# Ranking in two parts, maxima copied out of their bank, and a rearranged setup in an attention and expert kernel

### What does this kernel compute?

```python
qkv = x @ Wqkv + bqkv                       # H = 16 heads of 16
scores = stack([einsum('bhnd,bhnd->bhn', q, shift(k, delta)) for delta in OFFSETS]) * scale
alpha = softmax(where(n < delta, -inf, scores + pos_bias))
flat = sum over offsets of alpha * shift(v, delta)
x = layernorm(x + (flat * sigmoid(x @ Wgate + bgate)) @ Wout + bout)
logits = relu(x @ rw1 + rb1) @ rw2 + rb2
vals, ids = top_k(logits, 2);  probs = softmax(vals)
pos = cumsum(one_hot(ids)) - 1              # the rank of a token in its expert
keep = pos < 1024;  slot = (ids, clip(pos))
eo = relu(disp @ ew1 + eb1) @ ew2 + eb2     # disp: the kept tokens by slot
x = layernorm(x + sum over the two of eo[slot] * probs * keep)
```

### What does the change do?

- The maxima: both halves of the bank are copied to SBUF (m_farT, mT), the bank is given back after the copies, and the minimum is taken in place on the copy; a semaphore of its own (m_ready) lets SyncE store the result.
- The ranking's second step is cut in two: "c" does only what reads the bank, and "d", the rest, stands in slot 9.
- Setup: the bias of queries and keys is no longer regrouped through memory but loaded broadcast, multiplied by the identity and summed on VectorE. Four loads of rb2 become one. The table of positions is built before the weights' splits, the near offsets with one reversed copy for each vector in place of one for each offset, and its load is issued by ScalarE. GpSimd sets one of the two key buffers. The first batch waits for the stored vectors and the biases where it uses them, not at the end of setup.
- Clearing: 2 of the 8 pieces are cleared in setup in place of 6, three in slot 7 of the iteration before the first batch's and three more in slots 9, 11 and 13 of the next.

```diff
--- before.py
+++ after.py
@@ -50,7 +50,8 @@
 
 GP_BANKS, ST_BANKS = 3, 3
 CLEARINGS = 8
-CLEARED_IN_SETUP = 6
+CLEARED_IN_SETUP = 2
+CLEAR_AT = {(-1, 7): (2, 3, 4), (0, 9): (5,), (0, 11): (6,), (0, 13): (7,)}
 
 
 
@@ -59,7 +60,7 @@
     3: [("rank", "l"), ("proj", "vg1")], 4: [("outp", "t")], 5: [("rank", "c")],
     6: [("outp", "w"), ("maxp", "near0")],
     7: [("outp", "y"), ("maxp", "near1")], 8: [("maxp", "near2"), ("maxp", "near3")],
-    9: [("maxp", "far0")], 10: [("maxp", "far1"), ("rout", "t"), ("split", "x")],
+    9: [("maxp", "far0"), ("rank", "d")], 10: [("maxp", "far1"), ("rout", "t"), ("split", "x")],
     11: [("maxp", "t"), ("rout", "h0"), ("rank", "s0"), ("rank", "s1")],
     12: [("rout", "h1"), ("gate0", "den0"), ("gate0", "inv0")], 13: [("rout", "h2"), ("rank", "s2"), ("rank", "s3")], 14: [("rout", "h3")], 15: [("feat", "x")],
 }
@@ -226,7 +227,6 @@
     v_dram = [dram(f"v_dram{i}", (BLOCK + N, H * VW), F16) for i in range(2)]
     o_dram = dram("o_dram", (N, H * OW), FP32)
     qk_dram = [dram(f"qk_dram{i}", (2, 2, 2, P, N), F16) for i in range(2)]
-    bqk_dram = dram("bqk_dram", (4, P), FP32)
     m_dram = [dram(f"m_dram{i}", (H, N), F16) for i in range(2)]
     xln = dram("xln", (TOK + SPARE, D), FP32)
     disp = dram("disp", (SLOTS, ROW // 2), U32)
@@ -297,7 +297,7 @@
         eg = [sb(f"eg{i}", [P, TILES * H, HD], FP32) for i in range(2)]
         m_near = sb("m_near", [P, TILES, 2, PAIRS], F16)
         m_far = sb("m_far", [P, TILES, 2, PAIRS], F16)
-        m_nearT = sb("m_nearT", [H, N], F16)
+        m_farT = sb("m_farT", [H, N], F16)
         mT = sb("mT", [H, N], F16)
         p32 = sb("p32", [P, 4, 512], FP32)
         p16 = sb("p16", [P, 4, 2, 512], F16)
@@ -340,6 +340,7 @@
         o = [pb(f"o{i}", [P, 512], FP32) for i in range(2)]
 
         x_loaded, cleared = sem("x_loaded"), sem("cleared")
+        biases_in, vectors_stored = sem("biases_in"), sem("vectors_stored")
         setup(nc, g, locals())
 
 
@@ -353,7 +354,7 @@
         qk_hi, qk_split, qk_hi_stored, qk_lo_stored = sem("qk_hi"), sem("qk_split"), sem("qk_hi_stored"), sem("qk_lo_stored")
         hi_in, rest_in = [sem(f"hi_in{i}") for i in range(2)], [sem(f"rest_in{i}") for i in range(2)]
         v_hi, v_split, eg_ready = sem("v_hi"), sem("v_split"), sem("eg_ready")
-        m_copied, m_stored = sem("m_copied"), sem("m_stored")
+        m_copied, m_ready, m_stored = sem("m_copied"), sem("m_ready"), sem("m_stored")
         m_in = [sem(f"m_in{i}") for i in range(2)]
         exp_ready, pv_done = sem("exp_ready"), sem("pv_done")
         plo_dve, plo_pool = sem("plo_dve"), sem("plo_pool")
@@ -425,6 +426,8 @@
 
                     wait(sp, pv_done, n.at(UNIT_PAIRS))
                     sp.wait_ge(v_stored, n.at(16, 16))
+                    if n.i is None and n.c == 0:
+                        sp.wait_ge(pad_in, 32)
                     for u in range(2):
                         half = PAIRS * VW
                         src = bass.AP(v_dram[n.par].tensor, half * u, [[2 * half, 2 * BLOCK], [2 * half * BLOCK, N // BLOCK], [1, half]])
@@ -483,7 +486,7 @@
             def maxp(n, part):
                 if part != "t":
                     return
-                drained(sp, n, "maxp", "t", 0)
+                sp.wait_ge(m_ready, n.at(1, 1))
                 sync.dma_start(m_dram[n.par], mT[:, :]).then_inc(m_stored, 16)
                 sp.wait_ge(m_stored, n.at(16, 16))
                 for e in range(2):
@@ -526,8 +529,8 @@
 
             for i in range(2):
                 sync.dma_start(v_dram[i][0:BLOCK, :], v_near_flat[0:BLOCK, 0:H * VW]).then_inc(pad_in, 16)
-            sp.wait_ge(pad_in, 32)
             sync.dma_start(xln[TOK:TOK + SPARE, :], g["x_rows"][0:SPARE, :]).then_inc(spare_in, 16)
+            sp.wait_ge(vectors_stored, 64)
             load_tables()
             load_x(Batch(None, 1))
             run_iterations(sync, "sp", head, dict(proj=proj, maxp=maxp, outp=outp))
@@ -812,10 +815,10 @@
                         weights(*pair_at(it, k, EXP_AT[e]), e)
                 if pair_at(it, k, EVAC_AT) and pair_at(it, k, EVAC_AT)[1] < FAR_PAIRS:
                     evacuate_far(*pair_at(it, k, EVAC_AT))
-                if it.i is None and it.c == -1 and k == H - 1:
+                if it.i is None and (it.c, k) in CLEAR_AT:
 
                     act.wait_ge(rest_in[0], 64)
-                    for c in range(CLEARED_IN_SETUP, CLEARINGS):
+                    for c in CLEAR_AT[it.c, k]:
                         clear_slots(nc.scalar, disp, y16[0], c).then_inc(cleared, 16)
 
             def transposed(n, stage, used):
@@ -892,6 +895,8 @@
                         if ht == 0:
 
                             act.wait_ge(qk_split, n.at(4, 12) if n.i is not None else min(n.at(4, 12), 4 * B))
+                        if ht == 0 and n.i is None and n.c == 0:
+                            act.wait_ge(biases_in, 80)
                         if ht == 0 and (n.i is not None or n.c > 0):
                             full(act, n.shift(-1), "rank", "l", 0)
                         nc.scalar.activation(hid16[:, 0, ht, :], bank[:, :], ACT.Relu, bias=br1[:, ht:ht + 1], scale=1.0 / WS)
@@ -970,12 +975,12 @@
                     bank = full(dve, n, "maxp", "t", 0)
                     wait(dve, m_stored, n.at(16))
                     view = bank[0:H, :].bitcast(F16)
-                    nc.vector.tensor_copy(m_nearT[:, :], view[:, 0:N]).then_inc(m_copied, 1)
+                    nc.vector.tensor_copy(m_farT[:, :], view[:, N:2 * N]).then_inc(m_copied, 1)
+                    gp_done(nc.vector.tensor_copy(mT[:, :], view[:, 0:N]), n, "maxp", "t", 0)
                     dve.wait_ge(m_copied, n.at(1, 1))
-
-                    gp_done(nc.vector.tensor_tensor(mT[:, :].rearrange("h (a r) -> h r a", r=FAR_STEP),
-                                                    view[:, N:2 * N].rearrange("h (r a) -> h r a", r=FAR_STEP),
-                                                    m_nearT[:, :].rearrange("h (a r) -> h r a", r=FAR_STEP), ALU.min), n, "maxp", "t", 0)
+                    drained(dve, n, "maxp", "t", 0)
+                    by_class = mT[:, :].rearrange("h (a r) -> h r a", r=FAR_STEP)
+                    nc.vector.tensor_tensor(by_class, by_class, m_farT[:, :].rearrange("h (r a) -> h r a", r=FAR_STEP), ALU.min).then_inc(m_ready, 1)
                     return
                 for e in range(2):
                     bank = full(dve, n, "maxp", part, e)
@@ -1043,15 +1048,18 @@
 
                     bank = full(dve, n, "rank", "c", 0)
 
+                    nc.vector.tensor_tensor(rpos[:, :, :], bank[:, 0:E * TILES].rearrange("q (t e) -> q t e", t=TILES),
+                                            taken[:, :].unsqueeze(1).to_broadcast([P, TILES, E]), ALU.add).then_inc(r_step, 1)
+                    dve.wait_ge(r_step, n.at(RS, 6))
+                    gp_done(nc.vector.tensor_tensor(taken[:, :], bank[:, E * TILES:E * (TILES + 1)], taken[:, :], ALU.add), n, "rank", "c", 0)
+                elif part == "d":
+
                     dve.wait_ge(rexp_ready, n.at(1, 1))
                     nc.vector.tensor_scalar(rdiff[:, :], rexp[:, :], 1.0, None, ALU.add).then_inc(w_step, 1)
-                    nc.vector.tensor_tensor(rpos[:, :, :], bank[:, 0:E * TILES].rearrange("q (t e) -> q t e", t=TILES),
-                                            taken[:, :].unsqueeze(1).to_broadcast([P, TILES, E]), ALU.add).then_inc(r_step, 1)
+                    dve.wait_ge(r_step, n.at(RS, 6))
+                    nc.vector.tensor_scalar(rover[:, :, :], rpos[:, :, :], float(CAP), DROPPED, ALU.is_ge, ALU.mult).then_inc(r_step, 1)
                     dve.wait_ge(w_step, n.at(2, 1))
                     nc.vector.reciprocal(rprob[:, :, 0], rdiff[:, :]).then_inc(w_step, 1)
-                    dve.wait_ge(r_step, n.at(RS, 6))
-                    nc.vector.tensor_scalar(rover[:, :, :], rpos[:, :, :], float(CAP), DROPPED, ALU.is_ge, ALU.mult).then_inc(r_step, 1)
-                    gp_done(nc.vector.tensor_tensor(taken[:, :], bank[:, E * TILES:E * (TILES + 1)], taken[:, :], ALU.add), n, "rank", "c", 0)
                     dve.wait_ge(w_step, n.at(2, 2))
                     nc.vector.tensor_tensor(rprob[:, :, 1], rexp[:, :], rprob[:, :, 0], ALU.mult).then_inc(rprob_ready, 1)
                     dve.wait_ge(r_step, n.at(RS, 7))
@@ -1070,6 +1078,7 @@
             rprob_ready = sem("rprob_ready")
 
             dve.wait_ge(tables_in, 256)
+            dve.wait_ge(biases_in, 80)
             for e in range(2):
                 nc.vector.memset(near_bias0[STACK * e:STACK * e + BLOCK, :, :, 0:BLOCK], NEG16)
                 nc.vector.memset(near_bias0[STACK * e + BLOCK:STACK * (e + 1), :, :, 0:BLOCK], 0.0)
@@ -1096,6 +1105,8 @@
                 if part == "t":
 
                     pool.wait_ge(xres_loaded, n.at(16, 16))
+                    if n.i is None and n.c == 0:
+                        pool.wait_ge(biases_in, 80)
```

(59 more changed lines are left out.)

### What did one profiled run look like?

One profiled execution on the slowest core, in us unless ns is written; L12 is line 12 of the kernel. 1 busy time (PEld: TensorE's weight loads), 2 busy tenths in 40 slices (PEclk: granted clock), 3 DMA queues, 4 the chain that ended last, 5 costly groups with the idle time before them and its releaser, 6 DMA issues. The chain is left out here.

```text
span 1826.2 us, 69624 instructions
## 1 busy us (share of the span) xinstructions
PE 1369.5 (75%) x31232; PEld 872.2 (48%) x31232; DVE 965.3 (53%) x2122; ACT 903.4 (49%) x1552; POOL 696.3 (38%) x652
## 2 busy tenths in 40 slices
PE   0566697877878787787878778687653999999960
PEld 0234454544445454554545455454431566676640
DVE  3215365565547566565566556565462555555425
ACT  2243373544636454464655537364442766555526
POOL 2231243443526344363544436352342123222245
PEclk9766686877869787787877779686576999999985
DMA  9463352534335263443625334252203344444239
GB/s 214 95 179 91 103 115 83 148 90 119 91 96 139 76 151 76 108 95 86 138 80 133 72 103 103 85 125 65 60 16 87 111 96 94 107 110 96 36 35 368
DMA packets 195696, 195.14 MB, mean 107 GB/s; under 512 B 62847, under 2 KB 179663, under 8 KB 192160
## 3 DMA queue, kind: packets, MB, share of 16 engines
q1 hardware_dynamic: 177872, 167.18, 34.8%
q0 software_dynamic: 15360, 15.10, 5.3%
q10 hardware_dynamic: 2176, 8.52, 1.9%
HBM read 115.37 MB, written 86.25 MB: 110 GB/s over the span
## 5 line engine op out<-in xcount | busy, mean ns | idle before, releaser
L404 POOL TENSOR_TENSOR p<-p 128x512 f16<-128x512 f32 x96 | 131.0, 1365 | 285.9 <-ACT p L807 285.8
L827 ACT COPY featT<-gp 128x1024 f16<-128x1024 f16 x96 | 92.7, 1015 | 253.3 <-PE gp L552 253.2
L559 PE MATMUL gp<-featT,wr 128*128 128x512 f16 x768 | 196.1, 414 | 22.1 <-DVE mT L976 16.9
L1124 POOL DMA_INDIRECT disp<-y,sidx x128 | 176.4, 1378 | 52.3 <-issue 37.8
L404 DVE TENSOR_TENSOR p<-p 128x512 f16<-128x512 f32 x96 | 83.6, 871 | 204.9 <-ACT p L807 204.7
L1402 POOL DMA_INDIRECT xln<-y,place x64 | 103.5, 1617 | 220.6 <-DVE y L1544 202.1
L1440 PE MATMUL up<-rowsT,w 128*128 128x512 f16 x768 | 172.3, 385 | 9.2 <-DVE w L1517 5.4
L1454 PE MATMUL dn<-w,h 128*128 128x256 f16 x1536 | 170.1, 273 | 0.0
L806 ACT ACTIVATE p<-st 128x512 f16<-128x512 f32 x192 | 116.3, 606 | 87.6 <-PE st L584 43.3
L1454 PEld LDWEIGHTS dn<-w,h 128*128 128x128 f16 x1536 | 149.7, 98 | 17.3
L1501 ACT ACTIVATE h<-up,b 128x512 f16<-128x512 f32 x128 | 88.2, 689 | 130.1 <-PE up L1440 71.8
(11 more groups left out here) (174 smaller groups left out, 2700.8 us busy)
## 6 DMA issues: line engine op xcount, KB each, us to landing
v_near<-v_dram SPq DMA_DIRECT2D x32, 528.0 KB, 7.8
qk_dram<-qk SPq DMA_DIRECT2D x64, 256.0 KB, 3.4
o_dram<-o_far SPq DMA_DIRECT2D x64, 136.0 KB, 3.3
o_back<-o_dram SPq DMA_DIRECT2D x16, 544.0 KB, 3.9
v_dram<-vs SPq DMA_DIRECT2D x16, 528.0 KB, 3.3
v_far<-v_dram SPq DMA_DIRECT2D x64, 132.0 KB
disp<-y ACTq DMA_DIRECT2D x8, 1040.0 KB, 23.1
rows<-disp SPq DMA_DIRECT2D x16, 520.0 KB, 3.4
```

Source lines behind the costliest of these rows:

```text
L404: engine.tensor_tensor(p16[:, b, 1, :], p32[:, b, :], p16[:, b, 0, :], ALU.subtract).then_inc(is_split, 1)
L559: last = nc.tensor.matmul(dst, lhs(a, c), rhs(b, c), start=(k == 0), stop=(k == len(todo) - 1))
L827: gp_done(nc.scalar.copy(featT[:, i, :, :].rearrange("f c t -> f (c t)"), bank[:, :].bitcast(F16)), n, stage, PART_OF_T[stage], i)
L1124: nc.gpsimd.indirect_dma_start(out=disp[:, :], out_offset=bass.IndirectOffsetOnAxis(ap=sidx[:, t, k:k + 1], axis=0), in_=y16[n.par][:, t, ...
```

### What were the times without the change?

| | |
|---|---|
| time, median of 3 runs | 1824.6 us (1817.06 to 1826.7) |
| profiled execution: time, span | 1827.93 us, 1826.2 us |
| granted TensorE clock, mean | 0.792 |
| busy: TensorE | 1369.5 us (75%) |
| busy: TensorE's weight loads | 872.2 us (48%) |
| busy: VectorE | 965.3 us (53%) |
| busy: ScalarE | 903.4 us (49%) |
| busy: GpSimd | 696.3 us (38%) |
| DMA | 195.14 MB, mean 107 GB/s |

### What was expected?

TensorE was taken to carry the batches' time, with short waits that other engines end. From 1824.6 us, setup took 18, maxima 15 and ranking 6, giving 1785.6, say 1786 us; range 1764 to 1808.

### What happened to the run time?

New time over old: 0.9733, so faster.

The changed kernel took 1774.85 us (median of 4 runs, 1768.02 to 1783.24) beside 1825.65 us for the kernel before: a ratio of 0.9733, 95% interval 0.9681 to 0.9786, or 51 us less. The profiled execution has a span of 1774.4 us against 1826.2 us.

A forecast was written before the change was run, and what follows sets the result against it.

The forecast's parts named there:

- The direction: Whole kernel: the change makes it faster, chance 0.93, against same 0.04 and slower 0.03.
- the wait for the bank: Batches: TensorE waited for the maxima's bank 11 times between 200 and 1100 us, 1.2 us each, 13.4 us in all.
- the reason why the ranking gains little: Batches: VectorE then waits 3.25 us for the output's round trip, which starts no earlier; the next maxima stand behind it.
- Maxima, forecast 15 us: Batches: a 0.4 us copy frees the bank 1.9 us earlier, covering the wait; 19 us over 16 batches, 15 counted.
- The minimum, feared at 4 us: VectorE's minimum in place, both sides strided, costs some 4 us instead of 2.29; strongest way to slower, 0.03, 1845 us.
- The second half of that danger: Batches: the slower minimum delays the hidden layer's splits by 2 us a batch, 32 us in all.
- Ranking, forecast 6 us: Batches: residual sum begins up to 2 us sooner, taking most of 1.8 us a batch, 29 us; only a fifth counted.
- Setup, forecast 18 us: Ahead of the batches: first batch starts at about 33 us instead of 50.73, 18 us less, 12 to 22 likely.

### Why was the prediction right, and where its parts were off?

The main cause of the 51 us is idle time of TensorE taken away in two places. The larger is the bank of the maxima, which VectorE held while it took a strided minimum of 2.3 us; giving it back after two copies of 0.4 us won 24 to 28 us. The other is ahead of the first batch, where small transfers and the clearing of the expert slots held up setup; it won 15 us. The parts, each as a ratio to the kernel before and in us of 1829: setup and clearing alone 0.9918 (15 us); the same with the maxima copied out of their bank 0.9763, 28 us more on the same chip; the whole change, with the cut ranking as well, 0.9730 on another chip, 6 us more and within the scatter. The prediction said 1786 us and the kernel took 1774.85, inside the range of 1764 to 1808. The direction held, and so did the wait for the bank and the reason why the ranking gains little. Two terms were off: the one for the maxima was 9 to 13 us too small, and the one for setup came near its number by two errors that offset each other, which is luck.

**Maxima, forecast 15 us, measured 24 to 28.** Undoing the copies alone raised the ratio from 0.9730 to 0.9862, 1.3% or 24 us, across two chips; putting them into the kernel with setup and clearing alone gave 28 us (25 by the medians) on one chip. The forecast took the wait for the bank at 1.2 us a batch, 19 us in all, and counted 15 of them. The wait itself was 16.4 us in the kernel with setup and clearing alone and 19.4 us where only the copies were undone, so most of what was missed lies elsewhere. One thing that the forecast left out is what follows such a wait: the clock. Windows of the kernel before around one of them, and of the changed kernel at the same products (stretch, length, busy us of TensorE, its weight loads, VectorE, ScalarE and GpSimd, granted clock, DMA share, GB/s):

```profile
784.00:786.00 2.00, 0.13 (x16) 0.03 (x4) 2.00 (x2) 0.91 (x2) 1.82 (x2) 1.00 0.00 0
786.00:788.00 2.00, 1.90 (x6) 0.73 (x7) 1.97 (x5) 0.00 (x0) 2.00 (x1) 0.61 0.03 8
788.00:790.00 2.00, 2.00 (x7) 0.74 (x6) 2.00 (x1) 1.27 (x2) 1.70 (x2) 0.54 0.48 166
```

```profile
755.00:757.00 2.00, 2.00 (x11) 0.89 (x10) 2.00 (x2) 1.15 (x3) 1.99 (x1) 1.00 0.01 4
```

In the kernel before TensorE was nearly idle from 784 to 786 us, waiting for the minimum, and then worked at a granted clock of 0.61 and 0.54, near the 1.2 GHz level: twelve products took 4.45 us. Without the wait the clock stayed at 1.00, the 2.4 GHz level, and they took 2.76. The wait cost 1.97 us there and the clock 1.7 us more. The Trainium skill, in TensorE: Matmul & The Clock Gate, Part 1, describes these two levels and that recent activity decides between them; the windows agree.

At this place the clock's price is real, but in the sum of the kernel it does not show. With the copies undone the router's products took 5.6 us more (193.6 against 188.0), while the products for queries and keys took 5.0 us less (113.1 against 118.1) and those of the output 4.2 less (56.3 against 60.5). Over all products TensorE was busy 1355.7 us with the copies undone and 1363.2 us with them; of the two kernels on one chip, 1358.5 without them and 1366.1 with them. The mean granted clock of these profiles did not rise with the copies either (0.799 without and 0.792 with them, and 0.793 and 0.787). So the gain is all idle time, 28.1 us less of it in the one pair and 32.8 in the other, of which the wait for the bank is 19.4 and 16.4. The rest is spread over many groups of products and wasn't traced to a cause. For the change as a whole TensorE's busy time fell by 6.3 us (1369.5 to 1363.2) of the 51.8 us of the span. That the router's products won 25 us of idle and busy time together, near the 24 us of the runs, is a coincidence of this group.

**The minimum, feared at 4 us, stayed at 2.4.** The danger named was that a minimum in place would cost 4 us. It took 2.44 us, against 2.31 from the bank, so reading one input from the bank was not what made it slow; contiguous copies of as many elements took 0.40. What both forms share is a 32-byte step between elements on one input and the output. The Trainium skill, in SBUF — State Buffer, Door 1: The DMA port swizzle, says that an access pattern pays for each new 16-byte line; the durations agree, though no run here varied the step. The second half of that danger, a delay of the hidden layer's splits behind the minimum, did appear: ScalarE waited 23.2 us in all for these splits where it had waited 0.4. But it had waited for TensorE's products there before, and its idle time ahead of this step went from 54.3 to 52.8 us, so there the delay took the place of another wait.

**Ranking, forecast 6 us, measured 6 to 10.** Putting the ranking together again raised the ratio from 0.9730 to 0.9763, 6 us across two chips and with overlapping intervals. On one chip, and with the minimum still read from its bank, the cut took the ratio from 0.9918 to 0.9862, 10 us, or 6.3 us by the medians, and there the runs don't overlap (1787.27 to 1796.77 us against 1798.10 to 1805.45). The reason given held too: in the changed kernel the cut removed 25.2 us of TensorE's waits for the residual sum, and the following wait, for the next maxima, grew from 42.9 to 67.1 us, because VectorE reached the output's round trip earlier and waited 88.4 us for it instead of 49.4. A wait was turned into another.

**Setup, forecast 18 us, measured 15 net of 29.4.** The first batch was expected at 33 us and started at 21.33. The forecast kept most of the 22 us of the small loads' issue; they fell to 1.14 us. That is its first error. The start of the first batch is also not the place to read setup from, as the wait for the stored vectors was moved behind it. What those vectors hold up is the load of the tables for the first scores, and there both halves of the change count:

| kernel | first batch starts | tables loaded from |
|---|---|---|
| before | 50.73 us | 53.80 us |
| before, with the clearing moved alone | 41.28 us | 44.55 us |
| changed, with six pieces cleared in setup again | 23.43 us | 38.87 us |
| changed | 21.33 us | 25.05 us |

At the tables the rearranged setup is worth 14.9 us and the clearing another 13.8; the clearing alone is worth 9.25. Which part of the rearranged setup won how much (the bias's round trip, the small loads, the earlier table, the moved waits) no run separates. The forecast then counted the early start as kept, and that was its second error: of the 9.45 us that the clearing moved alone won at the first batch, the time shows nothing (0.9992, 0.9969 to 1.0015). In the kernel with setup and clearing alone, 8 of 29.4 us are gone by the third batch's maxima; in the one with the clearing alone, 8 of 9.45. Part of it can be seen. In each of the six profiled runs with three pieces in slot 7, TensorE stops in the first batch's far maxima for 3.4 to 3.8 us with no engine to wait for; in the kernel before and the one with the clearing in setup that stop is 0.5 us or none. In the next batch, where one piece is written, TensorE stops at the same products for 3.2 to 4.1 us in the six runs and for 1.59 us in the other two. The changed kernel, both stops:

```profile
60.67 0.72 PE L726 MATMUL gp<-ks,qs 16*32 16x32 f16 x54 [3.67 <-issue]
...
134.15 0.25 PE L726 MATMUL gp<-ks,qs 16*32 16x32 f16 x2 [4.05 <-issue]
```

and the second of them in the kernel before:

```profile
156.67 0.26 PE L723 MATMUL gp<-ks,qs 16*32 16x32 f16 x2 [1.59 <-issue]
```

The three pieces are being written during the first stop, at about 400 GB/s, and land 8.2 us after their issue. Where a kernel has these stops, they stand ahead of the same instruction (the last 54 of a group of 64 products, and the last 2 of such a group a batch later). The profile of the changed kernel counts a queue of instructions among the DMA queues, 241 packets and 3.95 MB in the run, two of them between 51 and 62 us. That the engine lacked its next instructions, whose load was held up behind the pieces, fits this and is argued, not shown. In the kernel with setup and clearing alone the two stops (3.61 us, and 3.53 in place of 1.59) are some 5 of the 8 us; the other 3, and what is missing from 21 to 15 us (10 to 20) behind the third batch's maxima, weren't located.

**What stays open** is what the clearing's place is worth beside the new setup. With six pieces in setup the ratio was 0.9791 (0.9765 to 0.9817) on one chip, and 0.9730 (0.9695 to 0.9765) for the changed kernel on another: 0 to 1.2%. The traces show both sides: with six pieces in setup the table loads wait for vectors stored behind the clearing and the first maxima come 10 us later (75.04 against 64.98), but the batches run without the pieces, and at the third batch's maxima only 3.4 us of that are left (215.52 against 212.12). The Trainium skill, in DMA: Bandwidth & Descriptors, Issuing engines are not separate DMA queues, says that transfers issued by ScalarE and SyncE share the same 16 engines, and the trace agrees: the far vectors' stores, issued by SyncE, took 21.6 us to land behind six pieces issued by ScalarE and 9.8 us behind two.

### What carries over to other kernels?

Give a PSUM bank back by a plain copy where the operation on it is slow and TensorE needs the bank. The products behind such a wait can run at the lower clock (here 1.97 us of waiting brought 1.7 us more), but don't add that price up before looking at TensorE's busy time over the whole kernel: here other products ran slower by as much, and only idle time was won. Before counting a removed wait as gained, look for the next one on the same engine; if a transfer that doesn't start earlier ends it, most of the gain moves there. In a setup, look at the first use of each result and not only at the start of the first batch, as a wait that is moved behind that start hides what still holds the result up. A bulk write moved out of setup is paid again where it lands, so judge it by the time at the end.

### What did the runs show that was not expected?

- Of TensorE's clock: one wait of 1.97 us was followed by 4 us at a granted clock of 0.54 to 0.61; yet with these waits gone TensorE's busy time over the kernel was some 7.5 us longer and not shorter, in both pairs of kernels that differ in the copies alone (1355.7 and 1363.2, 1358.5 and 1366.1 us).
- The two small loads of biases were issued in 1.14 us where five, behind the element-wise stores of the bias, had taken 21.97 us, and 10.22 us with four megabytes less to write beside them.
- With three pieces of 1040 KB written while TensorE runs small products it stopped for 3.4 to 3.8 us in every run that had them there, and with one piece written a batch later for 3.2 to 4.1 us, where it stops for 1.59 us without one.
